# First cross-attention: half chunks of values and keys, an earlier turn of the maxima, more additions and the quotient on GpSimd

### What does this kernel compute?

```python
x = rms_norm(hidden_states, ln_post_cross_w)
cq = heads(ci @ cq_w, NH, CHD)                    # ci is that x; 16 x 56 rows, 128 channels
ckv = encoder_outputs @ ckv_w                     # 16 x 1500 rows
ck, cv = jnp.split(ckv, 2, axis=-1)
ck, cv = (heads(ck, NH, CHD), heads(cv, NH, CHD))
scores = jnp.einsum('bhqd,bhkd->bhqk', q * scale, k)
p = jax.nn.softmax(scores.astype(jnp.float32), axis=-1)
cctx = jnp.einsum('bhqk,bhkd->bhqd', p, v)
```

### What was edited?

Each chunk of values or keys is made in two halves, in two tiles: the first half after the scores of its tile, the second half ahead of the scores of the next one in the table. ScalarE evacuates the chunk ahead of the exponentials of the next tile, and VectorE makes the low part of the keys in the same tile. The second half of the last chunk of keys is made between the products with ones. The turn of the maxima goes ahead of the scores of tile 8, and its evacuation ahead of the exponentials. The units run four instead of five ahead. GpSimd makes nine additions (ten tiles) instead of seven, and TensorE multiplies two tiles and the sum by ones. GpSimd forms the quotient, after the third addition of the next batch.

```diff
@@ -436,12 +436,11 @@
 
 
 
-        UNITS_AT = 5
-        VALUES_AT = {0: 0, 1: 1, 3: 2}
-        KEYS_AT = {4: 0, 6: 1, 9: 2}
-        LOW_AT = {5: 0, 7: 1, 10: 2}
+        UNITS_AT = 4
+        VALUES_AT = {0: (0, 0), 1: (0, 1), 2: (1, 0), 3: (1, 1), 4: (2, 0), 5: (2, 1)}
+        KEYS_AT = {6: (0, 0), 7: (0, 1), 9: (1, 0), 10: (1, 1), 11: (2, 0), 12: (2, 1)}
         TURN_AT = 8
-        SUMS = NT - 5
+        SUMS = NT - 3
         ADDED = NT - SUMS
         KR = 3 * GR + QG
 
@@ -727,6 +726,12 @@
                 nc.gpsimd.tensor_tensor(z_few, z_half[:, :, 0, :], z_half[:, :, 1, :], ALU.add)\
                     .then_inc(sem("z_one_each"), 1)
 
+            def quotient(b):
+
+                pool.wait_ge(sem("z_inverted"), b + 1)
+                nc.gpsimd.tensor_tensor(XA[:, 1, b * S:(b + 1) * S], z_few[:, 0, :], z_few[:, 1, :], ALU.mult)\
+                    .then_inc(sem("z_done"), 1)
+
             for b in range(B):
                 if b > 0:
                     divide(b - 1)
@@ -739,7 +744,10 @@
                     first = z_p[0] if t == 1 else z_sum[b % 2]
                     nc.gpsimd.tensor_tensor(z_sum[b % 2][0:TK, :], first[0:TK, :], z_p[t % 4][0:TK, :], ALU.add)\
                         .then_inc(sem("z_sums"), 1)
+                    if b > 0 and t == 3:
+                        quotient(b - 1)
             divide(B - 1)
+            quotient(B - 1)
             emptied(pool, ("cdense", 1, 1))
             emptied(pool, ("q1", 1))
             for p in range(2):
@@ -947,8 +955,11 @@
                 if t >= 4:
                     act.wait_ge(sem("z_pv"), g - 3)
                     act.wait_ge(sem("z_sums"), SUMS * b + max(t - 4, 1))
+                elif b > 0 and t < SUMS - 7:
+                    act.wait_ge(sem("z_pv"), g - 3)
+                    act.wait_ge(sem("z_sums"), SUMS * (b - 1) + 8 + t)
                 elif b > 0:
-                    act.wait_ge(sem("z_added"), ADDED * (b - 1) + t + 1)
+                    act.wait_ge(sem("z_added"), ADDED * (b - 1) + t - (SUMS - 7) + 1)
                 s = 2 * (t % 2)
                 nc.scalar.activation(z_p[t % 4][0:TK, :].rearrange("p (k n) -> p k n", k=2), psum[0:TK, s:s + 2, 0:2 * GC],
                                      ACT.Exp, scale=float(CHD0) ** -0.5 / (UP * UP)).then_inc(sem("z_probs"), 1)
@@ -978,16 +989,18 @@
                 for t in range(NT):
                     if t == 0 and b > 0:
                         evacuate(b - 1)
+                    if b + 1 < B and t in VALUES_AT and VALUES_AT[t][1] == 1:
+                        values(b + 1, VALUES_AT[t][0])
+                    if b + 2 < B and t in KEYS_AT and KEYS_AT[t][1] == 1:
+                        high_keys(b + 2, KEYS_AT[t][0])
+                    if b + 1 < B and t == TURN_AT:
+                        shifts(b + 1)
                     if t + 1 < NT:
                         exps(b, t + 1)
                     elif b + 1 < B:
                         exps(b + 1, 0)
-                    if b + 1 < B and t == TURN_AT:
-                        shifts(b + 1)
-                    if b + 1 < B and t in VALUES_AT:
-                        values(b + 1, VALUES_AT[t])
-                    if b + 2 < B and t in KEYS_AT:
-                        high_keys(b + 2, KEYS_AT[t])
+                if b + 2 < B:
+                    high_keys(b + 2, PIECES - 1)
             evacuate(B - 1)
 
             def attention(x, l, total):
@@ -1393,13 +1406,10 @@
                     dve.wait_ge(sem("z_turned"), b)
                 V.tensor_reduce(z_max[0:PR, :], z_mx[0:PR], AX_X, ALU.max, negate=True).then_inc(sem("z_max"), 1)
 
-            def divide(b):
+            def invert(b):
 
                 dve.wait_ge(sem("z_one_each"), b + 1)
                 V.reciprocal(z_few[:, 1, :], z_few[:, 1, :]).then_inc(sem("z_inverted"), 1)
-                dve.wait_ge(sem("z_inverted"), b + 1)
-                V.tensor_tensor(XA[:, 1, b * S:(b + 1) * S], z_few[:, 0, :], z_few[:, 1, :], ALU.mult)\
-                    .then_inc(sem("z_done"), 1)
 
             for c in range(PIECES):
                 low_keys(0, c)
@@ -1425,11 +1435,13 @@
                         maximum(m, k)
                         if k == UNITS - 1:
                             combine(m)
-                    if b + 2 < B and t in LOW_AT:
-                        low_keys(b + 2, LOW_AT[t])
+                    if b + 2 < B and t in KEYS_AT and KEYS_AT[t][1] == 1:
+                        low_keys(b + 2, KEYS_AT[t][0])
                     if b > 0 and t == 3:
-                        divide(b - 1)
-            divide(B - 1)
+                        invert(b - 1)
+                if b + 2 < B:
+                    low_keys(b + 2, PIECES - 1)
+            invert(B - 1)
             dve.wait_ge(sem("z_done"), B)
 
             def attention(x, l, total):
@@ -1848,32 +1860,35 @@
                 product(("cq", h), [(w_cq[:, k], XN[:, k, half(h)]) for k in range(KD)])
 
 
-            def keys(b, c):
-
-                if c == 0:
+            def keys(b, c, side):
+
+                if side == 0 and c == 0:
                     pe.wait_ge(sem(f"z_ctx{b % 2}"), 16 * (b // 2 + 1))
                     if b > 0:
                         pe.wait_ge(sem("z_values"), PIECES * b)
-                else:
+                elif side == 0:
                     pe.wait_ge(sem("z_kl"), PIECES * b + c)
-                if c == PIECES - 1 and b > 1:
-                    pe.wait_ge(sem("z_shifts"), b)
-                pe.matmul(bank[7][:, 0:PC], w_ck, z_ctx[b % 2][:, c * PC:(c + 1) * PC], start=True, stop=True)\
-                    .then_inc(sem("z_k"), 1)
-
-            def values(b, c):
-
-                if c == 0:
+                    if c == 1 and b > 1:
+                        pe.wait_ge(sem("z_shifts"), b)
+                at = slice(side * (PC // 2), (side + 1) * (PC // 2))
+                mm = pe.matmul(bank[7][:, at], w_ck, z_ctx[b % 2][:, c * PC:(c + 1) * PC][:, at], start=True, stop=True)
+                if side == 1:
+                    mm.then_inc(sem("z_k"), 1)
+
+            def values(b, c, side):
+
+                if side == 0 and c == 0:
                     pe.wait_ge(sem("z_kl"), PIECES * (b + 1))
                     if b == 1:
                         pe.wait_ge(sem("z_shifts"), 1)
-                else:
+                elif side == 0:
                     pe.wait_ge(sem("z_values"), PIECES * b + c)
-                for j in range(4):
+                for j in range(2 * side, 2 * side + 2):
                     t = 4 * c + j
                     mm = pe.matmul(bank[7][0:TK, j * C:(j + 1) * C], z_ctx[b % 2][:, t * TK:(t + 1) * TK], w_cv,
                                    start=True, stop=True)
-                mm.then_inc(sem("z_v"), 1)
+                if side == 1:
+                    mm.then_inc(sem("z_v"), 1)
 
             def unit(b, k):
 
@@ -1894,7 +1909,7 @@
                 pe.wait_ge(sem("z_max"), b + 1)
 
                 if b + 1 < B:
-                    pe.wait_ge(sem("z_kl"), PIECES * (b + 1) + (2 if b > 0 else 3))
+                    pe.wait_ge(sem("z_kl"), PIECES * (b + 1) + (1 if b > 0 else PIECES))
                 else:
                     pe.wait_ge(sem("z_values"), PIECES * (b + 1))
                 for e in range(2):
@@ -1915,16 +1930,15 @@
                                    KS[0:KR, b % 2, g, t * TK:(t + 1) * TK], QS[0:KR, g, b, :], start=True, stop=True)
                 mm.then_inc(sem("z_scores"), 1)
 
-            def sums(b):
-
-                for i in range(ADDED):
-                    if i == ADDED - 1:
-                        pe.wait_ge(sem("z_sums"), SUMS * (b + 1))
-                    part = z_p[(SUMS + 1 + i) % 4] if i < ADDED - 1 else z_sum[b % 2]
-                    for g in range(QG):
-                        mm = pe.matmul(bank[6][g * GR:(g + 1) * GR, GC:2 * GC], z_ones[0:TK, :],
-                                       part[0:TK, g * GC:(g + 1) * GC], start=(i == 0), stop=(i == ADDED - 1))
-                    mm.then_inc(sem("z_added"), 1)
+            def sums(b, i):
+
+                if i == ADDED - 1:
+                    pe.wait_ge(sem("z_sums"), SUMS * (b + 1))
+                part = z_p[(SUMS + 1 + i) % 4] if i < ADDED - 1 else z_sum[b % 2]
+                for g in range(QG):
+                    mm = pe.matmul(bank[6][g * GR:(g + 1) * GR, GC:2 * GC], z_ones[0:TK, :],
+                                   part[0:TK, g * GC:(g + 1) * GC], start=(i == 0), stop=(i == ADDED - 1))
+                mm.then_inc(sem("z_added"), 1)
 
             def attended(b, t):
 
@@ -1944,11 +1958,14 @@
             for h in range(2):
                 emptied(pe, ("cq", h))
             for c in range(PIECES):
-                keys(0, c)
+                for side in range(2):
+                    keys(0, c, side)
             for c in range(PIECES):
-                values(0, c)
+                for side in range(2):
+                    values(0, c, side)
             for c in range(PIECES):
```

(26 more changed lines are left out.)

### Where does the old version spend its time?

The page is one execution under the profiler, slowest core; times in us unless marked ns, Lnnn a source line. Parts: engine busy times, 40 slices in busy tenths (PEclk is TensorE's granted clock), DMA queues, the critical chain, the costliest instruction groups (busy, mean ns, idle before and its releaser), DMA issues.

```text
span 1728.8 us, 22247 instructions
## 1 busy us (share of the span) xinstructions
PE 1527.6 (88%) x8274; PEld 795.9 (46%) x8275; DVE 976.1 (56%) x1410; ACT 621.7 (36%) x997; POOL 473.5 (27%) x377
## 2 busy tenths in 40 slices
PE   7667569999999988998996789999899989999998
PEld 3234225455454444445663335555434345555344
DVE  6775456666666735412334657677542667777541
ACT  1132226655656652003553223333313233333221
POOL 1540025665665761000000104333000123343000
PEclk9877569999999998998998889999999999999999
DMA  6000512232232214002311000110012100000000
GB/s 234 0 1 3 117 36 66 70 90 65 70 90 57 62 28 127 0 0 72 108 71 53 32 0 27 31 33 19 2 33 68 58 9 28 27 28 19 3 0 22
DMA packets 37829, 80.42 MB, mean 47 GB/s; under 512 B 5564, under 2 KB 23756, under 8 KB 37708
## 3 DMA queue, kind: packets, MB, share of 16 engines
q1 hardware_dynamic: 37712, 78.91, 15.7%
HBM read 56.79 MB, written 0.92 MB: 33 GB/s over the span
## 4 chain that ended last, share of the span: by engine, by line
PE 73%; DVE 17%; ACT 4%; issue 3%; POOL 1%; DMA 0%; SPq 0%; DVEq 0%; POOLq 0%; ACTq 0%
PE psum L1722 20%; PE psum L2242 7%; DVE WA L1386 5%; PE psum L1888 4%; PE psum L1914 3%; PE psum L1939 3%; PE psum L2189 3%; PE psum L1861 3%; DVE WBZ L1625 3%; PE psum L2057 3%; PE psum L1874 3%; PE psum L2217 2%; PE psum L2219 2%; PE psum L2250 2%; PE psum L2234 2%
## 5 line engine op out<-in xcount | busy, mean ns | idle before, releaser
L1386 DVE TENSOR_REDUCE WA<-psum 112x2 f32<-112x1000 f32 x192 | 230.5, 1200 | 141.3 <-PE psum L1888 141.1
L953 ACT ACTIVATE WBZ<-psum 125x896 f32<-125x896 f32 x192 | 176.0, 917 | 158.0 <-PE psum L1914 122.2
L1116 ACT ACTIVATE WA<-psum,y_bias 125x448 f32<-125x448 f32 x192 | 121.4, 634 | 253.5 <-PE psum L2237 253.5
L740 POOL TENSOR_TENSOR XN<-XN,WBZ 125x896 f32<-125x896 f32 x96 | 199.9, 2082 | 15.3 <-ACT WBZ L953 1.8
L2242 PE MATMUL psum<-WA,ctxN 125*128 125x448 f32 x384 | 179.1, 550 | 0.4 <-ACT WA L1116 0.4
L1613 DVE TENSOR_REDUCE y_max<-psum 112x1 bf16<-112x375 f32 x256 | 129.8, 538 | 65.3 <-PE psum L2219 65.0
L769 POOL TENSOR_TENSOR XN<-const,y_max 112x896 bf16<-112x896 f32 x32 | 53.7, 1679 | 335.2 <-DVE y_max L1613 326.5
L1888 PE MATMUL psum<-WA,XB 32*112 32x500 f16 x384 | 84.6, 435 | 39.8 <-DVE WA L1386 39.8
L1914 PE MATMUL psum<-R 100*125 100x224 f16 x768 | 116.3, 274 | 0.0
L760 POOL TENSOR_SCALAR ctxT<-ctxT 128x375 f32<-128x375 f32 x32 | 56.1, 1754 | 199.1 <-ACT std L839 196.5
L1625 DVE RECIPROCAL WBZ<-WBZ 128x224 f32<-128x224 f32 x68 | 105.1, 1547 | 1.2
(11 more groups left out here) (257 smaller groups left out, 2630.1 us busy)
## 6 DMA issues: line engine op xcount, KB each, us to landing
R<-WA SPq DMA_DIRECT2D x192, 93.8 KB, 2.2
ctxT<-in_ctxT SPq DMA_DIRECT2D x12, 750.0 KB, 4.3
R<-in_ctxT SPq DMA_DIRECT2D x12, 750.0 KB, 5.5
WA<-in_ctxT SPq DMA_DIRECT2D x8, 750.0 KB, 4.1
ctxT<-in_ctxT SPq DMA_DIRECT2D x32, 187.5 KB
ctxN<-in_ctx SPq DMA_DIRECT2D x32, 187.5 KB
WBZ<-in_x_w SPq DMA_DIRECT2D x4, 1024.0 KB, 6.4
WA<-in_x_wq SPq DMA_DIRECT2D x2, 1024.0 KB, 6.7
```

The costliest lines, as they stand in the source:

```text
L740: nc.gpsimd.tensor_tensor(z_sum[b % 2][0:TK, :], first[0:TK, :], z_p[t % 4][0:TK, :], ALU.add)\
L953: nc.scalar.activation(z_p[t % 4][0:TK, :].rearrange("p (k n) -> p k n", k=2), psum[0:TK, s:s + 2, 0:2 * GC], ACT.Exp, scale=float(CHD0) * ...
L1116: nc.scalar.activation(y_pT[t][0:TK, g * HALF:(g + 1) * HALF], bank[2 + u % 3][0:TK, 0:HALF], ACT.Exp, bias=y_bias[0:TK, bass.ds(b * NT + ...
L1386: V.tensor_reduce(z_mx[0:PR, r:r + 3:2, c], psum[0:PR, 4:6, 0:PC], AX_X, ALU.max)\
```

### How long did it take before?

| what | us |
|---|---|
| time, median of three runs (1728.01 to 1730.13) | 1729.98 |
| the profiled execution's own time | 1730.58 |
| its span | 1728.8 |
| PE busy in the span | 1527.6 |
| DVE busy | 976.1 |
| ACT busy | 621.7 |
| POOL busy | 473.5 |
| first and last score unit of the stage (L1888) start at | 207.5 and 624.2 |
| first and last product with the values (L1939) start at | 246.1 and 653.4 |

### What was expected?

TensorE (23.6 us) and GpSimd (23.7 us) bound a batch, taken as 24.1 us: 31 us less over 15 batches, the last batch's additions costing 4.4 us, net 27 us. Predicted 1703 us, 8 times in 10 between 1693 and 1718.

### What happened to the run time?

The kernel needs nearly the same time, 0.43% less.

The kernel after takes 1721.98 us (median of seven runs, 1717.02 to 1725.05), the kernel before 1728.45 us in the same comparison: ratio 0.9957, 95% interval 0.9944 to 0.9970, 6.5 us less. The forecast was 1703 us. The profiled execution after took 1717.02 us, the fastest of the seven; its span is 1715.2 us, 13.6 us under the 1728.8 us of before. So the two profiles lie further apart than the medians. Its mean granted clock is 0.930 of full speed, that of the other six executions 0.925 to 0.929, that of the profiled execution before 0.938.

What follows compares the result with a forecast made beforehand.

Steps and rivals of the forecast that it cites:

- 2.1 us less in each of 15 batches: First cross-attention: a batch falls from 26.21 to 24.1 us, 31 us in all over 15 batches.
- Half chunks fit into the room of the tiles without a chunk: Plain tiles leave TensorE about 0.48 us; six 2.28 us tiles come near 1.80 us, 2.9 us less for a batch.
- GpSimd as tight as TensorE: GpSimd's loop of masking, nine additions, quotient, last product and evacuation takes 23.7 us a batch, against TensorE's 23.6 us.
- Two further additions cost 4.4 us: Last batch, without maxima and held by GpSimd: its two further additions lengthen it by 4.4 us.
- slow quotient to save: Last batch: VectorE's slower quotient goes, set beside the 4.4 us cost; no size of its own given.
- The forecast's strongest rival: GpSimd's longer chain delays exponentials through four buffers, 2.5 us per loop: batch 26.3 us, kernel 1736 us; slower had chance 0.07.

### Why was the prediction wrong on the time, and where it was right?

The kernel came out 6.5 us faster (1721.98 against 1728.45 us); the forecast was 27 us, at 1703. The main cause of the difference is TensorE's clock in batch 0, the first of the 16 batches of the first cross-attention. In the profile the kernel before is granted full clock (2.4 GHz) from about 247 us, the changed kernel only from about 279 us; until then it runs at 1.2 GHz, and its batch 0 takes 43.9 us from the first scores to the first evacuation (ScalarE's reading of the finished batch, once for each), against 29.8 us. With the values made in whole chunks in batch 0 alone (eight products at once instead of twice four), and everything else changed, the clock rose at about 245 us, batch 0 took 29.3 us, and the kernel took 1703.96 us, 18 us less. With all half chunks kept and eight products that compute nothing ahead of batch 0, the clock rose at about 227 us, batch 0 took 25.2 us, and the kernel took 1699.59 us.

The forecast took 2.1 us off each of 15 batches and added 4.4 us for the last. Set beside the two profiles, in us:

| part | forecast | after less before |
|---|---|---|
| ahead of batch 0 | 0 | -5.0 |
| batch 0 | -2.1 | +14.1 |
| batches 1 to 13 | -27.3 | -22.0 |
| batch 14 | -2.1 | +1.6 |
| batch 15, the last | +4.4 | +0.05 |
| behind the stage | 0 | -2.3 |
| sum | -27 | -13.6 |

About 5 us of what lies ahead and behind is spread between executions and not the change; about 2 us ahead of batch 0 come from the change, which makes one unit of scores for the maxima fewer there; the forecast had left that out.

- **The step that failed: "2.1 us less in each of 15 batches".** It took lengths of tiles from the middle of the stage, where the granted clock is 1.00, and applied them to batch 0, which begins at 0.50. Batch 0 became 14.1 us longer in the profiles, and making its values in whole chunks again gave back 18 us on the medians. In the kernel before, the clock rose behind the first whole chunk of values in batch 0 (its products start at 244.20 us); just this work was split up by the change, and the prediction had no term for that.
- **Half chunks fit into the room of the tiles without a chunk: nearly right.** Tiles of 2.28 and 1.80 us became tiles of 1.83 to 1.88 us, a little over the 1.80 us that was taken. The room had been put at 0.48 us for a tile, the difference of the two lengths; the row itself shows TensorE idle for 0.35 us. The tile with the turn of the maxima takes 2.25 us. A middle batch takes 24.52 us; 24.1 was forecast, 26.21 us was the batch before. The gain of a middle batch was 1.69 us instead of 2.1, and it holds for 13 batches: 22.0 us.
- **GpSimd as tight as TensorE: nearly.** Its chain of masking, nine additions and quotient takes 22.10 us of the 24.51 us, and it idles 2.4 us. With eight tiles added on GpSimd instead of ten, and two more on TensorE, a middle batch took 25.27 us, so TensorE bounds it and the move of two tiles is worth 0.75 us.
- **"Two further additions cost 4.4 us" in the last batch: wrong.** It took 23.74 us before and 23.79 after. Before, GpSimd ended its seven additions at 651.95 us, and 5.6 us followed until the evacuation at 657.54: the last tile's exponentials, its products with the values, and the products with ones of four tiles and of the sum. After, the last tile's work ran beside the eighth and ninth additions, which ended at 645.15, and the evacuation began 1.1 us later. The two additions took the place of that remainder. About 1.5 us of that remainder are the clock, which had fallen there (mean 0.54 from 646.4 us to 657.54): the products with ones of four tiles took 3.21 us, against 1.70 us in a middle batch. Nor was there a slow quotient to save: in the last batch VectorE's took 0.22 us, and GpSimd's takes 0.30. What GpSimd did cost fell into batch 14, whose last four tiles have no maxima: 23.43 instead of 21.81 us, with TensorE waiting 2.07 us for GpSimd's sum.
- **The forecast's strongest rival**, GpSimd holding back the exponentials in every batch, did not come: with two additions fewer on GpSimd the kernel took 1729.26 us, 7.3 us more.

With full clock through batch 0 in both kernels the forecast is near in size, and part of that is luck. With eight further key products ahead of batch 0 the changed kernel took 1699.59 us, and the kernel before with nine such products 1722.45 us: 22.9 us apart, against the 27 us forecast. In the profiles of these two, batches 1 to 13 gained 22.0 us where 27.3 were forecast and batch 14 lost 1.6 where 2.1 were to be gained; that the last batch did not lose its 4.4 us (it gained 0.25) made up for about half of this.

The Trainium skill, "TensorE: Matmul & The Clock Gate", section "What's actually happening", says that the throttled state is the default and that activity releases it. The added products agree: behind them the clock rose at about 227 us. Batch 0 after does not fit so simply: the profile counts TensorE as busy for 10.00 of 10 us in the windows from 240 to 280 us, and the granted clock is 0.50 until about 279. What about the halves keeps the clock down, their size, their place in the tile or their spread over six tiles, was not taken apart and stays open.

### What carries over to other kernels?

Before durations of a tile are applied to a whole stage, read the granted clock at the stage's start: if it begins at half clock, ask what work ends that, and whether the change thins out or moves that work. A stage that enters at half clock can be worth a few products that compute nothing; here eight of them, placed where TensorE waited for VectorE (from the first unit of maxima to the first scores it took 32.2 us with them and 31.9 without), brought 22 us, where the change alone had brought 6.5; the kernel before, whose clock rose earlier by itself, gained only 5.4 us from nine of them. And take the first, the last and the last but one batch as cases of their own: here they differed from the middle ones by +14.1, +0.05 and +1.6 us against -1.69.

### What did the runs show of the hardware that was not expected?

The profile counts TensorE as busy for 10.00 of every 10 us from 240 to 280 us, and it was granted half clock nearly to the end, in the changed kernel (rise at about 279 us) and again in the one with eight tiles added on GpSimd (0.50 up to 280 us, rise at about 281). In both the rise came while TensorE made the products with ones that end batch 0; they start at 277.81 and 278.43 us. In two kernels whose batch 0 has whole chunks of eight value products, the rise came at about 245 and 247 us, behind the first of them. Once at full clock, the half chunks did not bring it down: it is 1.00 from 280 to 600 us of the changed kernel. The mean granted clock of the seven executions after ranges from 0.925 to 0.930 and their times from 1725.05 to 1717.02 us, the extremes of the one with the extremes of the other.

In the last batch the clock fell back to half in both kernels: its mean is 0.54 from 646.4 to 657.54 us before, and 0.73 over the whole last batch after. Before, TensorE waited 0.30 to 1.25 us ahead of its products with the values in six of the twelve tiles there.

In the kernel before, VectorE's quotient (128x56, fp32) took 1.02 to 1.55 us in 15 batches, as at 620.32 and 637.16 us, where GpSimd was adding at the same time, and 0.22 us for the last batch, where GpSimd stood idle. That the additions are the reason was not tested.
